# A graph, attention and MLP block for 256 tokens on one core: output products split by tile and column half, with reordered and merged steps around them

## What was changed

The second tile of the products `ffn_o` and `cr_o` is summed in two banks of 256 columns, and its statistics are taken by half. The first product, `mix_v`, starts with the first tile alone. The low parts of the spatial output are made by half. Six further steps: the inverses of the softmax sums are written to their spread form by one instruction; `sp_q` is split from its bank with no scaled copy, and the weight and bias of `sp_k` carry the scale; the router of layer 1 pools tokens that are not yet normalized, with the inverse deviations as the other operand; its Gelu is called once ahead; the `up` product starts at the first of two chunks; and on VectorE, GpSimd and TensorE some steps stand in another order or change engines (`mix_k`, `mix_p`, `sp_q` low parts, `diagonals`, `edge_sums`).

```diff
-        + attention_jobs("ffn") + both("ffn_o")
+        + attention_jobs("ffn") + ["ffn_o.0", "ffn_o.1a", "ffn_o.1b"]
...
-        + both("cr_o", "xT4") + [f"up.{j}" for j in range(FC // 2)] + both("down"))
+        + ["cr_o.0", "cr_o.1a", "cr_o.1b"] + both("xT4") + [f"up.{j}" for j in range(FC // 2)] + both("down"))
...
-LOW_ON_VECTOR = [... ("mix_k", (3,)), ("mix_q", (1, 3)), ("ffn_k", range(DC)),
+LOW_ON_VECTOR = [... ("mix_k", (2, 3)), ("mix_q", (1, 3)), ("ffn_k", range(DC)),
+                                                        ("sp_q", (3,)),
...
 # TensorE, both_tiles (mix_v)
+                for t in range(NT):
+                    high_out(pe, f"xT0.{t}")
+                    for c in range(LAG):
+                        pe.wait_ge(high_done, quarter(w, c) + 1)
+                        mm(pss[t][:, :], src[0][:, c, token(t)], parts(quarter(w, c))[0], start=c == 0, stop=False)
...
 # TensorE, projected (ffn_o, cr_o)
-                pss = [take(f"{w}.{t}") for t in range(NT)]
+                jobs = [(f"{w}.0", 0, slice(0, D)), (f"{w}.1a", 1, slice(0, N)), (f"{w}.1b", 1, slice(N, D))]
+                sums = {job: take(job) for job, _, _ in jobs}
...
+                for job, t, cols in jobs:
+                    with_heads_high(job, t, cols, 0)
+                for job, t, cols in jobs:
+                    with_heads_high(job, t, cols, 1)
...
 # TensorE, fresh_features (up)
+                    if first and i == 0:
+                        first()
+                        for j in range(2):
+                            features_with_high(pss[j], w, src, j, (0,), True)
+                        high(0)
...
 # TensorE, router of layer 1
-            keep_warm(8)
-            sums = take("r1.sum")
-            for t in range(NT):
-                pe.wait_ge(ln_out, 2 * LN_X3 + t + 1)
-                for c in range(DC):
-                    last = mm(sums[:, c:c + 1], XN[:, t, token(c)], V[:, 0, 0, P:P + 1], ...)
-                if t == 0:
-                    keep_warm(2)
+            def pool_tokens(t):
+                stored(pe, f"per_o.{t}")
+                pe.wait_ge(mean_scaled, t + 1)
+                for c in range(DC):
+                    mm(sums[:, c:c + 1], X[:, t, token(c)], rstd[:, t:t + 1], ...)
+                return mm(sums[:, 0:DC], V[:, 0, 0, P:P + 1].broadcast_to([P, P]),
+                          pool_t[:, t, 0:1].broadcast_to([P, DC]), ...)
+
+            pool_tokens(0)
+            keep_warm(8)
+            pool_tokens(1).then_inc(full_of("r1.sum"), 1)
+            keep_warm(3)
+            router_hidden(1)
+            pe.wait_ge(ln_out, 2 * LN_X3 + NT)
             turned = [take(f"xT3.{j}") for j in range(2)]
             turn_chunks("xT3", turned, ZN, LN_Z, 0)
-            router_hidden(1)
+            router_logits(1)
             turn_chunks("xT3", turned, ZN, LN_Z, 1)
-            router_logits(1)
...
 # VectorE, attention
-                    link(v.reciprocal(rprob[:, :, hs].rearrange("p t h -> p h t"), psum_[:, hs, :]))
-                    v.tensor_copy(spread(j).rearrange("p t (h n) -> p t h n", n=64),
-                                  rprob[:, :, hs].unsqueeze(3).broadcast_to([P, NT, 4, 64])).then_inc(sums_inverted, 1)
+                    v.reciprocal(spread(j).rearrange("p t (h n) -> p t h n", n=64),
+                                 psum_[:, hs, :].rearrange("p h t -> p t h").unsqueeze(3).broadcast_to([P, NT, 4, 64]))\
+                        .then_inc(sums_inverted, 1)
...
-            source_hots(4)
             dve.wait_ge(consts, ALL_CONSTS)
             diagonals("mix")
+            source_hots(4)
...
+            def halves_stats(w, dst):
+                for i, job in enumerate((f"{w}.1a", f"{w}.1b")):
+                    at = slice(i * N, (i + 1) * N)
+                    filled(dve, job)
+                    v.tensor_tensor(dst[:, 1, at], bank(job)[:, 0:N], dst[:, 1, at], ALU.add).then_inc(read_of(job), 1)
+                    stored(dve, job)
+                    last = v.bn_stats(bn[:, i, :], dst[:, 1, at])
...
-            for j in range(2):
-                scaled_query(f"sp_q.{j}", j, lambda c: scol[:, c:c + 1])
-            for j in range(2):
-                query_low("sp", j)
+            v.tensor_scalar(scol[:, DC:2 * DC], scol[:, DC:2 * DC], SCALE, None, ALU.mult).then_inc(key_bias, 1)
+            dve.wait_ge(key_bias, 1)
+            for j in range(2):
+                job = f"sp_q.{j}"
+                dve.wait_ge(q_high, 2 * SPLIT_SCORES.index("sp") + j + 1)
+                for f in range(2):
+                    c = 2 * j + f
+                    last = v.scalar_tensor_tensor(QR[1][:, c, :], bank(job)[:, f * N:(f + 1) * N], scol[:, c:c + 1],
+                                                  QR[0][:, c, :].bitcast(F32), ALU.add, ALU.subtract)
+                last.then_inc(read_of(job), 1)
...
 # ScalarE
             turned_high("per.oT", OT)
+            act.wait_ge(params_loaded, 16 * 7)
+            s.activation(hid_c[:, :], column("r1_b1"), ACT.Gelu)
             for t in range(NT):
-                act.wait_ge(ln_out, 2 * LN_X3 + t + 1)
+                act.wait_ge(ln_var, 2 * LN_X3 + t + 1)
                 s.copy(X[:, t, :], bank(f"per_o.{t}")[:, :]).then_inc(read_of(f"per_o.{t}"), 1)
```

More of the change, by code:

```diff
@@ L144 @@
 SPLIT_SCORES = ["ffn", "sp", "cr"]
-LAST_JOB = {w: f"{w}.1" for w in WEIGHTS} | {"graph": "g.out.1"}
+LAST_JOB = {w: f"{w}.1" for w in WEIGHTS} | {"graph": "g.out.1", "ffn_o": "ffn_o.1b", "cr_o": "cr_o.1b"}
 LAST_JOB |= {f"up_{i}": f"up.{2 * i + 1}" for i in range(4)} | {f"down_{i}": "down.1" for i in range(4)}
 ROW_DONE = {"mix_k": "mix_k.1", "mix_v": "mix_v.1", "gnn": "mix_p.1", "mix_p": "mix_p.1", "graph_in": "g.hid",
-            "graph_out": "g.out.1", "sp_v": "sp_v.1", "tm_v": "tm_v.1", "cr_v": "cr_v.1", "cr_o": "cr_o.1",
+            "graph_out": "g.out.1", "sp_v": "sp_v.1", "tm_v": "tm_v.1", "cr_v": "cr_v.1", "cr_o": "cr_o.1b",
             "down": "down.1"}
@@ L187, in held_last @@
     return next((RING_HOLDS[m] for m in range(n - RAW, -1, -RAW) if RING_HOLDS[m] is not None), None)
-LOW_ON_VECTOR = [4 * WEIGHTS.index(w) + c for w, cs in (("mix_v", (1, 3)), ("mix_k", (3,)), ("mix_q", (1, 3)), ("ffn_k", range(DC)),
+LOW_ON_VECTOR = [4 * WEIGHTS.index(w) + c for w, cs in (("mix_v", (1, 3)), ("mix_k", (2, 3)), ("mix_q", (1, 3)), ("ffn_k", range(DC)),
+                                                        ("sp_q", (3,)),
                                                         ("sp_k", range(DC))) for c in cs]
@@ L271, in build @@
         ve = sb("ve", [P, NT])
-        rstd = sb("rstd", [P, NT])
+        rstd = sb("rstd", [P, 2 * NT])
         half = sb("half", [P, NT])
@@ L280, in build @@
         psum_ = sb("psum_", [P, H, NT])
-        rprob = sb("rprob", [P, NT, H])
         den = sb("den", [P, NT, H])
@@ L326, in build @@
         full_form = sem("full_form")
-        split_high = sem("split_high")
+        split_high, first_chunk = sem("split_high"), sem("first_chunk")
         split_low = sem("split_low")
@@ L345, in build @@
         ln_var, ln_rstd, ln_out = sem("ln_var"), sem("ln_rstd"), sem("ln_out")
-        x_graph = sem("x_graph")
+        key_bias = sem("key_bias")
+        x_graph, mean_scaled = sem("x_graph"), sem("mean_scaled")
         biases_added, graph_bias = sem("biases_added"), sem("graph_bias")
@@ L504, in _ @@
                     index["sp"] = nc.sync.value_load(ridx[0:1, 2:3], min_val=0, max_val=K1 - 1)
-                if w == "sp_k":
-                    index["tm"] = nc.sync.value_load(ridx[0:1, 3:4], min_val=0, max_val=K1 - 1)
                 for name in ROW_BEFORE.get(w, []):
@@ L513, in _ @@
                 if w == "sp_v":
+                    index["tm"] = nc.sync.value_load(ridx[0:1, 3:4], min_val=0, max_val=K1 - 1)
                     load_row("sp_v")
@@ L619, in both_tiles @@
                 pss = [take(f"{w}.{t}") for t in range(NT)]
-                for c in range(DC + LAG):
+                for t in range(NT):
[3 more added lines that the diff above has]
+                        mm(pss[t][:, :], src[0][:, c, token(t)], parts(quarter(w, c))[0], start=c == 0, stop=False)
+                for c in range(LAG, DC + LAG):
                     if c < DC:
@@ L623, in both_tiles @@
                         for t in range(NT):
-                            mm(pss[t][:, :], src[0][:, c, token(t)], parts(quarter(w, c))[0], start=c == 0, stop=False)
-                    if c < LAG:
-                        continue
+                            mm(pss[t][:, :], src[0][:, c, token(t)], parts(quarter(w, c))[0], start=False, stop=False)
                     if c == LAG:
@@ L667, in projected, with with_heads_high @@
             def projected(w, name):
-                pss = [take(f"{w}.{t}") for t in range(NT)]
-                def with_heads_high(t, j):
+                jobs = [(f"{w}.0", 0, slice(0, D)), (f"{w}.1a", 1, slice(0, N)), (f"{w}.1b", 1, slice(N, D))]
```

(169 more changed lines are left out.)

## The computation

```python
x = x + _L0_gnn_ref(xn, ...) + _L0_mix_ref(xn[None], ...)[0]
x = x + _L0_ffn_ref(_layernorm(x)[None], ...)[0]            # softmax attention, output product wo ("ffn_o")
xn = _layernorm(x)
x = x + _L1_gnn_ref(xn, ...) + _L1_mix_ref(xn[None], ...)[0] # output product "per_o"
x = x + _L1_ffn_ref(_layernorm(x)[None], ...)[0]
# in _L1_ffn_ref:
pooled = x.mean(axis=1)
h = gelu(pooled @ router_w1.T + router_b1)
route = softmax(h @ router_w2.T + router_b2)
idx_s, idx_t = argmax(route[:, :K]), argmax(route[:, K:])
spatial_out = _spatial_experts(_ln(x, ...), idx_s, ...)      # q, k, v ("sp_q", ...), softmax attention, out ("sp_o")
temporal_out = _temporal_experts(_ln(x, ...), idx_t, ...)    # causal attention ("tm")
fused = _cross_mha(spatial_out, temporal_out, ...)           # attention ("cr"), output product "cr_o"
x = x + fused
return x + gelu(_ln(x, ...) @ mlp_w1.T + mlp_b1) @ mlp_w2.T + mlp_b2   # "up", "down"
```

## The kernel as it stood

| | |
|---|---|
| time, median of 3 runs | 341.33 us (340.93 to 341.63) |
| the profiled execution | 341.91 us, its span 340.1 us |
| TensorE matmul, weight load | busy 321.3 us (94%), 275.1 us (81%) |
| VectorE, ScalarE, GpSimd | busy 231.3 us (68%), 195.5 us (57%), 196.6 us (58%) |
| granted TensorE clock | 0.994 of full speed over the span |
| DMA | 45.93 MB, mean 135 GB/s |

### Profiler output for the unedited kernel

How to read it: one execution, slowest core, us unless ns; L and a number is a source line. 1 busy time by engine, 2 the same in 40 slices (tenths; PEclk the granted TensorE clock), 3 DMA queues, 4 the chain that set the end, 5 groups by cost and what they waited for, 6 DMA issues and landing times. The chain is left out here.

```text
span 340.1 us, 6449 instructions
## 1 busy us (share of the span) xinstructions
PE 321.3 (94%) x2223; PEld 275.1 (81%) x2223; DVE 231.3 (68%) x422; ACT 195.5 (57%) x464; POOL 196.6 (58%) x172
## 2 busy tenths in 40 slices
PE   7999989999989999999989799999999989999996
PEld 7789767699766899977888579878799857899884
DVE  4999997649696613586587786165528888999700
ACT  3898959446993433342467893466726783475300
POOL 4888740145991582600246997384676981679900
PEclk9999999999999999999989999999999999999999
DMA  7970570039994071000038998043133551000000
GB/s 230 350 295 1 129 251 1 2 116 291 387 336 142 29 182 44 27 2 0 0 113 264 364 392 305 25 144 135 71 135 113 196 170 64 31 3 1 2 31 31
DMA packets 25842, 45.93 MB, mean 135 GB/s; under 512 B 3794, under 2 KB 3794, under 8 KB 25810
## 3 DMA queue, kind: packets, MB, share of 16 engines
q1 hardware_dynamic: 25522, 45.47, 40.2%
q10 hardware_dynamic: 288, 0.05, 0.1%
HBM read 44.99 MB, written 0.52 MB: 134 GB/s over the span
## 5 line engine op out<-in xcount | busy, mean ns | idle before, releaser
L2047 POOL TENSOR_TENSOR wl<-wraw,wh 128x512 fp32r<-128x512 f32 x123 | 166.3, 1352 | 59.5 <-ACT wh L1757 48.3
L1757 ACT CAST wh<-wraw 128x512 fp32r<-128x512 f32 (+1 forms) x136 | 77.6, 623 | 20.6 <-PE bank L569 6.9
L578 PE MATMUL bank<-XT,wh 128*128 128x256 f32 x208 | 51.5, 286 | 1.4 <-issue 0.6
L578 PE MATMUL bank<-XT,wl 128*128 128x256 f32 x208 | 50.9, 283 | 0.0
L578 PEld LDWEIGHTS bank<-XT,wh 128*128 128x128 f32 x208 | 39.8, 191 | 2.8 <-issue 1.4
L578 PEld LDWEIGHTS bank<-XT,wl 128*128 128x128 f32 x208 | 39.8, 191 | 0.0
L2037 POOL TENSOR_TENSOR rstd<-ve,half 128x1 f32<-128x1 f32 x14 | 8.2, 589 | 46.9 <-DVE ve L1182 43.0
L1816 ACT ACTIVATE PR<-bank,nmax 128x256 f32<-128x256 f32 (+1 forms) x64 | 28.9, 468 | 6.0 <-DVE nmax L1356 3.1
L585 PE MATMUL bank<-XT,wh 128*128 128x256 f32 x208 | 28.7, 283 | 0.0
L585 PEld LDWEIGHTS bank<-XT,wh 128*128 128x128 f32 x208 | 26.6, 192 | 0.0
L565 PE MATMUL bank<-wh,XT 128*128 128x512 f32 x56 | 22.8, 408 | 1.5 <-POOL wl L2047 1.5
(11 more groups left out here) (314 smaller groups left out, 717.4 us busy)
## 6 DMA issues: line engine op xcount, KB each, us to landing
wraw<-in_weights SPq DMA_DIRECT2D x88, 256.0 KB, 5.9
wraw<-in_sp_w SPq DMA_DIRECT2D x28, 256.0 KB, 4.6
wraw<-in_ffn_w SPq DMA_DIRECT2D x24, 256.0 KB, 6.6
wraw<-in_tm_w SPq DMA_DIRECT2D x16, 256.0 KB, 7.1
rslot<-in_rows SPq DMA_DIRECT2D x9, 256.0 KB, 6.4
X<-in_x SPq DMA_DIRECT2D x2, 256.0 KB, 3.2
router_w<-in_routers SPq DMA_DIRECT2D x1, 512.0 KB
out<-ZN SPq DMA_DIRECT2D x2, 256.0 KB, 2.0
```

The source lines that it names most:

```text
L578: mm(ps[:, f * N:(f + 1) * N], part[:, token(2 * (j % 2) + f)], src[0][:, c, :], start=begin, stop=False, skip_group_check=True)
L1757: s.copy(parts(k)[0], raw(k, choice)).then_inc(high_done, 1)
L2047: g.tensor_tensor(lo, raw(k, choice), hi.bitcast(F32), ALU.subtract).then_inc(low_done[0], 1)
```

## Timing with the edit

Run time went up by 4.6%.

The changed kernel takes 357.69 us (355.36 to 359.03, four runs) against 341.48 us for the kernel before on the same chip: a ratio of 1.0465, 95% interval 1.0403 to 1.0526. It is 16.2 us slower where 4.5 us less were forecast. The profiled execution took 357.08 us, its span is 355.3 us (before 341.91 and 340.1).

A forecast was written before the change was run, and what follows sets the result against it. TensorE, busy 94% of the span, was taken as the bound, its idle stretches the gain: 5.7 us of gains less 0.5 gave 5.2, taken as 4.5 us. Forecast 336.8 us, between 333.5 and 343.0.

The forecast's parts named there:

- the merged spread step: At the waits for the softmax spread sums (2.0 us): one pass instead of reciprocal and copy takes perhaps 0.8 us off.
- the strongest way to a slower kernel: Spread reciprocal paid per element: 2.7 us in place of some 1.1, eight times, about 10 us, so 347 us; chance a quarter.
- an allowance for new waits: Whole kernel: part of the 5.2 us sum will turn into other waits, so 4.5 us is taken.
- the split: Output products in half-wide passes: costs about 0.3 us at `cr_o`, and 0.2 us for more, smaller matmuls; 0.5 us subtracted.
- the start by tile and the filling at the first router: Starting the first product by tile and filling around the first router give some 0.8 us.
- the low quarter: At the router: one low quarter handed to VectorE saves up to 0.5 us.
- The KV copies ahead of `source_hots(4)`: TensorE's 1.7 us wait for KV: placing `diagonals` ahead of `source_hots(4)` shortens it by 1.2 us.
- The query with no scaled copy: TensorE's 1.7 us wait for KR: spatial query without scaled copy on VectorE, key scaled by its weights, loses 1.2 us.
- The router of layer 1: Pooling from unnormalized tokens and a Gelu table (1.28 us) loaded early bring the route forward by 0.8 us.
- The split at `cr_o`: At `cr_o`, where VectorE is the pace: four half-wide passes for two whole ones cost about 0.3 us.
- the earlier start of `up`: First `up` product starts after one of two activations (1.02 us together): gains 0.4 us.

## Looking back

### Why the prediction was wrong

**The main cause.** The prediction counted the merged spread step as a gain of 0.8 us: one pass of VectorE for two. The merged step inverts each softmax sum 64 times over, 512 elements for each partition where 8 had been enough, and VectorE's reciprocal costs 6.2 ns for each further element (128x8 195 ns, 128x512 3342 ns, and 942 ns for 128x128 in a kernel that inverted only 16 of each head's 64 columns). The step takes 3.34 us in place of some 1.16 us, 0.20 for the eight inverses, 0.94 for the copy and a short gap. With this one edit undone and all else as changed the kernel took 338.6 us, faster than the 342.4 us of the kernel before on that chip; with this edit alone, put into the kernel before, it took 359.9 us. Nothing else in the change is needed to explain the slowdown.

**How 2.2 us in one instruction became 17 us.** It runs eight times. In the two attentions with no other products beside them, `ffn` and `cr`, both calls lie on the path, since the copies of probabilities that TensorE needs next wait behind them on VectorE; in `sp` and `tm` the first call hides behind the 5.8 us of the two products that TensorE does meanwhile, and only the second shows. Six times 2.18 us is 13.1 us, of the 17.0 us by which the four attentions grew. The other 3.9 us go with TensorE's clock after the waits: in the last attention the stretch behind a 2.57 us wait had a granted clock of 0.59 and its eight transposes took 1.76 us in place of 1.04. With unused matmuls in the waits the kernel took 352.7 us, about 5 us of the loss back, and `ffn`, `tm` and `cr`, now at a granted clock of 1.00, were still 4.4, 2.0 and 4.3 us longer than before: some two growths, one and two. In `sp`, where the clock was 0.94 in that execution, the division isn't shown.

**The step that failed.** It is the term of the sum for the merged spread: a gain of 0.8 us was forecast, which in effect has the wide reciprocal cost no more than the copy, and 17.5 us were lost where this edit stood alone. That a reciprocal might be paid by the element stood in the prediction as the strongest way to a slower kernel, with a chance of a quarter: it read 5 ns an element from the rows of 128x4 and 128x8 and called them too small to tell a rate from access overhead. The same view of the trace before held two more shapes, 1x1 with 151 ns and 128x2 with 166 ns. Four values that rise from 151 to 195 ns over 1, 2, 4 and 8 elements point to a price for each element; most other operations of that size rose less, a reduction of 1x8 with 149 ns, scalar operations on 128x1, 128x2 and 128x8 with 153, 155 and 166 ns, though one on 1x8 took 219 ns, so that these rows point to the rate and don't prove it. The slope read was near (5 against 6.2 ns, 2.7 against 3.34 us); its chance was too low. Its price, 10 us and so 347 us, was too small as well, since it left the clock out and took 1.6 us for each call where 2.2 us was added.

**The other terms.** With the two instructions of before put back (eight inverses, then the copy that spreads them) and all else as changed, the rest gained 3.8 us, against 4.4 us forecast for it before an allowance for new waits (5.7 less 0.8 for the spread step, less 0.5 for the split). The total was near, partly by luck, for its parts were less so. In the traces the start up to the scores of `ffn` became 1.6 us shorter (2.0 forecast, for KV, the start by tile and the filling at the first router), the stretch from `ffn_o` to the scores of `sp` 1.2 us (2.5 forecast, for the router, the low quarter and the query, less some of the split), and `tm` 0.7 us, for which nothing had been forecast:

- The KV copies ahead of `source_hots(4)`: 1.2 us forecast. With the two instructions put back TensorE's wait went from 1.7 to 1.3 us. The copies did end a microsecond earlier, but TensorE also arrived 0.6 us earlier, as the start of the kernel had already become shorter; two gains in a row on different engines don't add up here.
- The query with no scaled copy: 1.2 us forecast off the wait for KR. With the two instructions put back that wait went from 1.7 to 0.9 us, but it was 0.6 us in the changed kernel, 1.5 us with a quarter of the elements inverted and 2.4 us with unused matmuls in the waits, all with the same step, so no gain of this size is shown for the step. In the kernel before, the wait didn't end on the scaled copies on VectorE: VectorE's pass for KR itself waited 1.89 us for the high parts of KR, which ScalarE made only after four casts of weights, held up by a DMA transfer for `tm`:

```profile
187.78 2.59 ACT L1757 CAST wh<-wraw 128x512 fp32r<-128x512 f32 x4 [1.47 <-DMA wraw<-in_tm_w]
190.27 1.56 ACT L1837 ACTIVATE KR<-bank,scol 128x256 fp32r<-128x256 f32 x4
```

- The router of layer 1: 0.8 us forecast, and up to 0.5 us for a low quarter handed over. From the low pass of `per_o.1` to the start of `sp_k` the stage took 18.74 us before and 18.99 us with the two instructions put back: nothing gained. The choice of expert was written only 0.25 us earlier after `per_o`, and TensorE, its filling done sooner, then stood idle for 2.1 us in place of 1.0 us and ran the 32 high passes of `sp_q` in 5.57 us in place of 4.07 us.
- The split at `cr_o` costs, as forecast, 0.3 us on VectorE, and the earlier start of `up` gives some 0.4 us. Both are seen in the stage from `cr_o` to `up`: 10.79 us before, 10.68 us with the two instructions put back. There VectorE's timeline reads so:

```profile
283.06 0.41 DVE L1606 TENSOR_TENSOR XN<-bank,XN 128x256 f32<-128x256 f32 x1
283.51 0.43 DVE L1608 BATCH_NORM_STATS2 bn<-XN 128x6 f32<-128x256 f32 x1
283.85 0.41 DVE L1606 TENSOR_TENSOR XN<-bank,XN 128x256 f32<-128x256 f32 x1
284.30 0.43 DVE L1608 BATCH_NORM_STATS2 bn<-XN 128x6 f32<-128x256 f32 x1
```

Four half passes end 1.67 us after the first began, where two whole ones (0.69 us each) ended after 1.42 us. A half pass costs 0.6 of a whole one, and since VectorE was busy with the first tile until about the time that both halves were there, the earlier half bought next to nothing.

### What to carry to other kernels

Merging two instructions takes one pass away, but it can also move the dearer operation to the wider shape; price the merged instruction at its new size from a slope, and look for one in every shape that the trace has of it. Invert first and spread afterwards: a spread by copy cost 1.8 ns an element here (937 ns for 512) and the inverse 6.2. And when TensorE waits for another engine inside a pipelined loop, count the wait once for its length, and look whether the clock loses something behind it as well: it did behind five of the six waits for the spread sums here, of 1.8 to 2.8 us, and not behind the one of 1.3 us.

### What was not expected of the hardware

VectorE's reciprocal takes 6.2 ns for each further element of a partition, from 128x8 (195 ns) to 128x128 (942 ns) and on to 128x512 (3342 ns), while a copy of 128x512 took 667 to 937 ns. The Trainium skill, page "VectorE: DVE Perf Modes", section "First, the fixed hardware budget", says that the reciprocal is an iterative divide with a repeat count of 8; it gives no time. The rows here agree that it isn't an operation at the rate of the copies.

Waits of TensorE of 2.1 to 2.8 us were followed by a stretch at a lower granted clock: 0.59 over 4.2 us in the last attention, and 0.78 over the 7.6 us of `sp_q` behind the router's 2.1 us wait, in the changed kernel with reciprocal and copy put back. There the clock was 1.00 until that wait, where the kernel before had its low clock (0.84) ahead of `sp_q`, and 1.00 in it (bounds and length of the stretch; busy time and count of TensorE, of its weight loads, of VectorE, ScalarE and GpSimd; granted clock, DMA share, GB/s):

```profile
163.00:173.80 10.80, 9.68 (x71) 8.94 (x69) 7.87 (x25) 7.00 (x14) 1.73 (x3) 0.84 0.00 0
173.90:181.00 7.10, 6.34 (x51) 6.15 (x52) 5.62 (x9) 3.96 (x8) 5.60 (x4) 1.00 0.67 207
```

and with the two instructions put back:

```profile
161.80:172.30 10.50, 8.51 (x77) 8.11 (x75) 7.06 (x25) 5.12 (x12) 1.82 (x3) 1.00 0.01 2
172.40:180.00 7.60, 7.57 (x50) 7.60 (x51) 7.60 (x12) 5.45 (x10) 4.29 (x3) 0.78 0.84 239
```

Before, the low clock fell on unused matmuls; now it falls on the product, whose high passes take 1.5 us longer.
